# A recommendation tower: the block products of four blocks of a quad computed in one burst, in three PSUM banks

## The edit

A gram is now four blocks, all of a quad, so there are 32 bursts in place of 64. Blocks 0 to 2 of the quad go to `g_ps` (lower 64 rows) and `x1_ps` (upper 64), block 3 with both halves to `f_ps`; the second matmul into `f_ps` waits for the first. The gram of a quad stands at slot 7 of the next quad's second block, where the transposes of the scalars stand too. ScalarE copies the three banks at three places: `f_ps` at the gram's slot, `x1_ps` two slots later, `g_ps` four slots later. From the fifth quad on the transposed scalars are put into `f_ps`. The copy of the common factor into `f_ps` moves from slot 16 to slot 18 of the quad before, the first pair's multiplication from slot 20 to slot 21, and layer 3 begins at slot 34 in place of 29. With `GB` at 4 there are also eight `x2` buffers in place of four.

```diff
--- before.py
+++ after.py
@@ -101,7 +101,7 @@
 GATHERS_AT = [min((QUADS - 2) * EACH, 3 + int(_t * EACH / JB) + min(int(_t / 2), EACH - 3)) for _t in _times]
 
 
-FRONT = {"first": (-24,), "pair": (-20, -13, -6, 2), "layer1": (1, 3, 5, 7, 8, 10, 11), "scalars": (17,),
+FRONT = {"first": (-22,), "pair": (-19, -13, -6, 2), "layer1": (1, 3, 5, 7, 8, 10, 11), "scalars": (17,),
          "ec": (17,), "x1_high": (12,), "x1_low": (13,), "z1": (14,)}
 FRONT_OF_2 = {"first": (1,), "pair": (3, 6, 9, 11), "layer1": (9, 11, 13, 15, 17, 19, 20), "scalars": (4,),
               "ec": (5,), "x1_high": (21,), "x1_low": (22,), "z1": (23,)}
@@ -117,18 +117,26 @@
               "ec": ((2, 1),), "x1_high": ((2, 10),), "x1_low": ((3, 0),), "z1": ((3, 2),)}
 FRONTS = {2: FRONT_OF_2, 3: FRONT_OF_3, 4: FRONT_OF_4}
 
-GB = 2
+
+GB = JB
 GRAMS = BLOCKS // GB
 HALF = P // 2
 HB = BB // 2
-TURNED_AT = GB * HB * M1
+
+GRAM_STEPS = [(0, 3, "f", 0), (1, 0, "x1", 0), (0, 0, "g", 0), (1, 1, "x1", 1), (0, 1, "g", 1), (1, 2, "x1", 2),
+              (0, 2, "g", 2), (1, 3, "f", 1)]
+
+TURNED_AT = 2 * HB * M1
+TURNED_IN_G = 4
 MERGE_AT, MERGE_LATE_AT = 1, 4
 
-GRAM_PLACES = [(GB * n + 3, 7) for n in range(GRAMS - 1)]
-GRAM_PLACES[0:2] = (4, 6), (6, 9)
+GRAM_PLACES = [(GB * (n + 1) + 1, 7) for n in range(GRAMS - 1)]
+GRAM_PLACES[0] = (GB + 2, 9)
 GRAM_AT = {at: n for n, at in enumerate(GRAM_PLACES)}
-
-L3_FROM, L3_PARTS = 29, 14
+GRAM_TAKEN_AT = {divmod(b * CHUNKS + u + later, CHUNKS): (n, part)
+                 for n, (b, u) in enumerate(GRAM_PLACES) for part, later in enumerate((0, 2, 4))}
+
+L3_FROM, L3_PARTS = 34, 14
 Z_AFTER = L3_FROM + L3_PARTS
 
 
@@ -250,6 +258,12 @@
         y_dve = [bank(f"y_dve{i}") for i in range(YD)]
         x1_ps, g_ps, f_ps = bank("x1_ps"), bank("g_ps"), bank("f_ps")
         k1_banks = [*y_act, *y_dve]
+        gram_banks = {"g": g_ps, "x1": x1_ps, "f": f_ps}
+
+        def turned_of(v):
+            bank = g_ps if UNITS[v][0] < TURNED_IN_G else f_ps
+            return bank[:, TURNED_AT:TURNED_AT + JB * M]
+
         mlp_banks = [*y_act, *y_dve, x1_ps, f_ps]
 
 
@@ -269,11 +283,13 @@
         scalars_turned, l1_step, ya_ready, yd_ready = (
             sem("scalars_turned"), sem("l1_step"), sem("ya_ready"), sem("yd_ready"))
         g_done, z3_done, mlp_done = sem("g_done"), sem("z3_done"), sem("mlp_done")
+        f_lower_done = sem("f_lower_done")
 
         k1h_ready, k1_copied, first_copied, ec_ready, x1h_ready = (
             sem("k1h_ready"), sem("k1_copied"), sem("first_copied"), sem("ec_ready"), sem("x1h_ready"))
         scaled_ready, g_out, z_out, mlp_out, split_high = (
             sem("scaled_ready"), sem("g_out"), sem("z_out"), sem("mlp_out"), sem("split_high"))
+        f_out = sem("f_out")
 
         k0_ready, k1l_ready, ebd_cleared, pair_ready = (
             sem("k0_ready"), sem("k1l_ready"), sem("ebd_cleared"), sem("pair_ready"))
@@ -475,22 +491,22 @@
 
         @block.tensor
         def _(pe):
-            def wait_g_ps(scalars_before, grams_before, parties_before):
-
-                pe.wait_ge(ec_ready, scalars_before)
-                if grams_before:
-                    pe.wait_ge(g_out, grams_before)
-                if parties_before:
-                    pe.wait_ge(z_out, parties_before)
+            def wait_turned(v, at):
+
+                pe.wait_ge(ec_ready, v)
+                grams = grams_before(at)
+                if grams:
+                    pe.wait_ge(g_out, grams)
+                if UNITS[v][0] >= TURNED_IN_G:
+                    pe.wait_ge(pair_ready, len(PAIRS) * (v + 1))
 
             def scalars(v):
                 n, at, cols = UNITS[v]
                 pe.wait_ge(first_in[lane(v, 2)], loaded_count(v))
                 if v:
-                    grams = grams_before(place("scalars", 0, v))
-                    wait_g_ps(v, grams, sum(end < GB * grams for end in ENDS))
+                    wait_turned(v, place("scalars", 0, v))
                 for j in range(at // P, (at + cols) // P):
-                    ins = nc.tensor.transpose(g_ps[:, TURNED_AT + j * M:TURNED_AT + (j + 1) * M], rotated[n % 2][0:M, FIRST, j * P:(j + 1) * P],
+                    ins = nc.tensor.transpose(turned_of(v)[:, j * M:(j + 1) * M], rotated[n % 2][0:M, FIRST, j * P:(j + 1) * P],
                                               ident[0:M, 0:M])
                 ins.then_inc(scalars_turned, 1)
 
@@ -532,25 +548,36 @@
                 pe.wait_ge(x2_ready, last + 1)
                 pe.wait_ge(placed[last // JB % 2], placed_count(last // JB))
                 at = GRAM_PLACES[n] if n < len(GRAM_PLACES) else (BLOCKS, 0)
-                wait_g_ps(1 + sum(at > place("scalars", 0, v) for v in range(1, len(UNITS))), n, PARTY_OF_BLOCK[GB * n])
+
+                pe.wait_ge(ec_ready, 1 + sum(at > place("scalars", 0, v) for v in range(1, len(UNITS))
+                                             if UNITS[v][0] < TURNED_IN_G))
+                if n:
+                    pe.wait_ge(g_out, n)
+                if PARTY_OF_BLOCK[GB * n]:
+                    pe.wait_ge(z_out, PARTY_OF_BLOCK[GB * n])
+
                 units = 1 + sum(at > place("layer1", GROUPS - 1, v) for v in range(1, len(UNITS)))
                 assert units == 1 + sum(at > place("layer1", 0, v) for v in range(1, len(UNITS)))
                 pe.wait_ge(z1_out, units)
-                for i in range(GB):
-                    b = GB * n + i
-                    for half, bank in enumerate((g_ps, x1_ps)):
-                        rows, samples = slice(half * HALF, (half + 1) * HALF), slice(half * HB, (half + 1) * HB)
-                        ins = nc.tensor.matmul(bank[:, i * HB * M1:(i + 1) * HB * M1], x2[b % (2 * GB)][rows, :],
-                                               ebd[b // JB % 2][rows, b % JB, samples, :].rearrange("p b m -> p (b m)"),
-                                               start=True, stop=True)
+                units = 1 + sum(at > place("pair", len(PAIRS) - 1, v) for v in range(1, len(UNITS)))
+                assert units == 1 + sum(at > place("first", 0, v) for v in range(1, len(UNITS)))
+                pe.wait_ge(pair_ready, len(PAIRS) * units)
+                for half, j, name, k in GRAM_STEPS:
+                    b = GB * n + j
+                    if (name, half) == ("f", 1):
+                        pe.wait_ge(f_lower_done, n + 1)
+                    rows, samples = slice(half * HALF, (half + 1) * HALF), slice(half * HB, (half + 1) * HB)
+                    ins = nc.tensor.matmul(gram_banks[name][:, k * HB * M1:(k + 1) * HB * M1], x2[b % (2 * GB)][rows, :],
+                                           ebd[b // JB % 2][rows, b % JB, samples, :].rearrange("p b m -> p (b m)"),
+                                           start=True, stop=True)
+                    if (name, half) == ("f", 0):
+                        ins.then_inc(f_lower_done, 1)
                 ins.then_inc(g_done, 1)
 
             def layer3(i, first_field, end_field):
                 samples = PARTIES[i][1] * BB
                 if first_field == 0:
                     pe.wait_ge(g_out, ENDS[i] // GB)
-                    at = GRAM_PLACES[ENDS[i] // GB - 1] if ENDS[i] < BLOCKS else (BLOCKS, 0)
-                    pe.wait_ge(ec_ready, 1 + sum(at >= place("scalars", 0, v) for v in range(1, len(UNITS))))
                     if i == 0:
                         pe.wait_ge(k2_in, 16)
                 for m in range(first_field, end_field):
@@ -616,6 +643,11 @@
                 act.wait_ge(first_in[lane(v, 2)], loaded_count(v))
                 if v:
                     act.wait_ge(pair_ready, len(PAIRS) * v)
+                    here = place("first", 0, v)
+                    taken = sum(at < here for at, (gram, part) in GRAM_TAKEN_AT.items() if part == 0)
+                    if taken:
+                        act.wait_ge(f_out, taken)
+                    act.wait_ge(ec_ready, 1 + sum(place("ec", 0, w) < here for w in range(1, len(UNITS))))
                 nc.scalar.copy(f_ps[0:GP, 0:cols], rotated[n % 2][0:GP, FIRST, at:at + cols]).then_inc(first_copied, 1)
 
             def take_scalars(v):
@@ -627,7 +659,7 @@
                     act.wait_ge(acc_step, block_count(JB * (n - 3) - 1))
                     act.wait_ge(placed[n % 2], placed_count(n - 4))
                 first, end = at // P, (at + cols) // P
-                nc.scalar.copy(ec[n % 4][:, first:end, :], g_ps[:, TURNED_AT + first * M:TURNED_AT + end * M]
+                nc.scalar.copy(ec[n % 4][:, first:end, :], turned_of(v)[:, first * M:end * M]
                                .rearrange("p (j m) -> p j m", m=M))\
                     .then_inc(ec_ready, 1)
 
@@ -649,16 +681,23 @@
                                                ACT.Copy, scale=ec[n % 4][:, j, m:m + 1])
                 ins.then_inc(scaled_ready, 1)
 
-            def take_gram(n):
+            def take_gram(n, part):
+
                 act.wait_ge(g_done, n + 1)
                 i = PARTY_OF_BLOCK[GB * n]
```

(21 more changed lines are left out.)

## What the kernel has to compute

```python
def _L0_rec_ref(x0, k0, k1, k2):
    x = x0
    outputs = []
    for k in (k0, k1, k2):
        x = jnp.einsum('bhd,bmd,ohm->bod', x, x0, k)
        outputs.append(jnp.sum(x, axis=-1))
    return jnp.concatenate(outputs, axis=1)
e = jnp.stack([tbl_0[ids[:, 0]], ..., tbl_39[ids[:, 39]]], axis=1)
z = _L0_rec_ref(e, L0_rec_k0, L0_rec_k1, L0_rec_k2)
z = z.reshape(z.shape[0], -1)
h = jnp.concatenate([z, dense_ctx], axis=1)
h = jnp.maximum(h @ W_top1 + b_top1, 0.0)
h = jnp.maximum(h @ W_top2 + b_top2, 0.0)
y = h @ W_top3
```

## Baseline

| what | value |
|---|---|
| time, median of 3 runs | 1303.62 us (1301.01 to 1304.93) |
| time of the profiled execution | 1300.99 us |
| its span | 1299.3 us, mean granted TensorE clock 0.996 |
| TensorE (PE) busy | 1259.5 us, 97% |
| VectorE (DVE) busy | 1014.6 us, 78% |
| GpSimd (POOL) busy | 970.1 us, 75% |
| ScalarE (ACT) busy | 869.1 us, 67% |
| chain that ended last | PE 90%; POOL 3%; DVE 2%; DMA 2%; issue 1%; ACT 1% |
| DMA | mean 62 GB/s |

### Profiler output for the unedited kernel

The page is one execution under the profiler, slowest core; times in us unless marked ns, Lnnn a source line. Parts: engine busy times, 40 slices in busy tenths (PEclk is TensorE's granted clock), DMA queues, the critical chain, the costliest instruction groups (busy, mean ns, idle before and its releaser), DMA issues.

```text
span 1299.3 us, 20745 instructions
## 1 busy us (share of the span) xinstructions
PE 1259.5 (97%) x5498; PEld 939.3 (72%) x5498; DVE 1014.6 (78%) x2940; ACT 869.1 (67%) x2839; POOL 970.1 (75%) x842
## 2 busy tenths in 40 slices
PE   2999999999999999999999999999999999999978
PEld 1676777777787777777787777777777777877766
DVE  4888888888758888888847888888856888678843
ACT  4666777777547777777747777777745777577832
POOL 7878898888758888888847888888856888655700
PEclk9999999999999999999999999999999999999989
DMA  6423632222321222333321333332213332220100
GB/s 177 100 66 85 171 71 47 50 63 66 70 69 32 52 63 67 70 70 70 70 54 18 70 71 70 70 67 66 50 31 69 71 68 55 41 49 3 45 1 1
DMA packets 130175, 81.17 MB, mean 62 GB/s; under 512 B 91192, under 2 KB 98872, under 8 KB 129929
## 3 DMA queue, kind: packets, MB, share of 16 engines
q1 hardware_dynamic: 119666, 77.08, 24.6%
q0 software_dynamic: 10240, 2.64, 2.8%
q10 hardware_dynamic: 150, 0.12, 0.0%
HBM read 73.23 MB, written 3.94 MB: 59 GB/s over the span
## 4 chain that ended last, share of the span: by engine, by line
PE 90%; POOL 3%; DVE 2%; DMA 2%; issue 1%; ACT 1%; SPq 0%; POOLq 0%; ACTq 0%; DVEq 0%
PE x_ps L505 14%; PE y_dve L526 11%; PE y_dve L527 11%; PE y_act L526 11%; PE y_dve L528 10%; PE y_act L527 10%; PE y_act L528 10%; PE g_ps L557 6%; PE g_ps L543 3%; POOL e L428 2%; POOL partial L468 1%; DVE partial L771 1%; DMA rotated<-e_rows 1%; PE x_ps L543 1%; DVE x L783 1%
## 5 line engine op out<-in xcount | busy, mean ns | idle before, releaser
L648 ACT ACTIVATE scaled<-y_act,ec 128x128 f32<-128x128 f32 x2556 | 731.9, 372 | 368.1 <-PE y_act L528 367.1
L771 DVE SCALAR_TENSOR_TENSOR partial<-y_dve,ec,partial 128x128 f32<-128x128 f32 x2544 | 699.2, 339 | 226.2 <-PE y_dve L528 207.4
L468 POOL TENSOR_TENSOR partial<-partial,scaled 128x512 f32<-128x512 f32 x383 | 495.7, 1294 | 99.3 <-ACT scaled L648 72.7
L428 POOL DMA_INDIRECT e<-in_table,ids_all x320 | 306.6, 958 | 56.4 <-issue 23.3
L526 PE MATMUL y_dve<-k1h,x1h 128*128 128x512 f32 x641 | 324.3, 506 | 1.2 <-DVE x1l L744 1.0
L526 PE MATMUL y_act<-k1h,x1h 128*128 128x512 f32 x639 | 282.4, 442 | 1.2 <-issue 1.2
L527 PE MATMUL y_dve<-k1l,x1h 128*128 128x512 f32 x641 | 251.3, 392 | 0.0
L528 PE MATMUL y_dve<-k1h,x1l 128*128 128x512 f32 x641 | 250.2, 390 | 0.0
L527 PE MATMUL y_act<-k1l,x1h 128*128 128x512 f32 x639 | 249.8, 391 | 0.0
L528 PE MATMUL y_act<-k1h,x1l 128*128 128x512 f32 x639 | 249.1, 390 | 0.0
L468 POOL TENSOR_TENSOR partial<-scaled 128x512 f32<-128x512 f32 x128 | 165.7, 1294 | 109.3 <-ACT scaled L648 101.6
(11 more groups left out here) (137 smaller groups left out, 638.0 us busy)
## 6 DMA issues: line engine op xcount, KB each, us to landing
rotated<-e_rows SPq DMA_DIRECT2D x93, 560.0 KB
rotated<-e_rows SPq DMA_DIRECT2D x93, 80.0 KB
e<-in_table,ids_all POOLq DMA_INDIRECT x320, 6.4
ebd<-ec SPq DMA_DIRECT2D x256, 10.0 KB
G<-in_k_t SPq DMA_DIRECT2D x5, 512.0 KB, 5.5
k<-in_k_t SPq DMA_DIRECT2D x1, 2560.0 KB, 16.2
e_rows<-e SPq DMA_DIRECT2D x31, 80.0 KB, 2.4
e_rows<-e SPq DMA_DIRECT2D x31, 40.0 KB, 2.8
```

The costliest lines, as they stand in the source:

```text
L428: pool.indirect_dma_start(e[n % 3][:, g * D:(g + 1) * D], None, table, bass.IndirectOffsetOnAxis(ap=ids_all[:, n, g:g + 1], axis=0))\
L468: nc.gpsimd.tensor_tensor(into, first, scaled[:, i % RING, :], ALU.add).then_inc(sum_step, 1)
L648: ins = nc.scalar.activation(scaled[:, i % RING, k * P:(k + 1) * P], y_act[i % YA][:, k * P:(k + 1) * P], ACT.Copy, scale=ec[n % 4][:, j, ...
L771: nc.vector.scalar_tensor_tensor(out=into, in0=y_dve[i % YD][:, k * P:(k + 1) * P], scalar=ec[n % 4][:, j, m:m + 1], in1=into if c else su ...
```

## Measured

New time over old: 1.0063, so slower.

The changed kernel took 1311.43 us (median of 5 runs, 1309.21 to 1313.02) against 1303.62 us: a ratio of 1.0063, 95% interval 1.0051 to 1.0076, so it is slower by about 8 us. The forecast was 1300.5 us, between 1292 and 1308. The profiled execution of the changed kernel took 1309.65 us.

What follows compares the result with a forecast made beforehand. TensorE, busy 97% of the span, was taken to bound the kernel. A gain of 12.5 us less 9 us of stalls less 1 us of tail, given as some 3 us, led to 1300.5 us, between 1292 and 1308.

Steps and rivals of the forecast that it cites:

- The gain of a dropped burst: TensorE, one burst entry fewer per quad: about 0.4 us each, 31 times, about 12.5 us gross gain.
- ScalarE's lag: ScalarE after the larger burst: two copies of 492 elements at 0.7 us, lag 0.7 us, about what two banks bear.
- both engines' stalls together: TensorE waiting for VectorE and ScalarE, partly overlapping: 0.3 us per quad, 9 us given back.
- VectorE's stall: Where the dropped burst gave VectorE a pause: TensorE wants a bank before its release and stalls some 0.25 us.
- the release of the bank: Delay near 0.1 us after VectorE frees the first chunk's bank at about 718.45, wanted by TensorE at 718.31.
- The tail, 1 us: End of the kernel, with a last gram of four blocks and larger copies: 1 us longer.
- The other outcome that was named: Strongest way to slower: ScalarE's lag and the wait within the burst cost 0.7 us per quad, 1311 us; slower had chance 0.18.
- a wait inside the burst: Within the larger burst on TensorE: with ScalarE's lag it costs 0.7 us per quad in the slower outcome.

## Afterwards

### Why the kernel became slower where a small gain was forecast

**The main cause.** The larger burst's copies made ScalarE late, and TensorE stood still for it. Per quad the dropped burst saved TensorE 0.33 us, and a new stall of 0.49 us for ScalarE followed the larger burst: the time from one quad to the next (the period) became 35.79 us against 35.65. With the third of the gram's copies moved from four slots after the gram to eight, that stall went (7.6 us of waiting down to 1.1) and a stall of about 0.3 us for VectorE stood in its stead, period 35.63. With the second, third and fourth of VectorE's four pair multiplications of a quad put later as well, both were gone: period 35.27 us, and the kernel took 0.9962 of the time before (0.9950 to 0.9974). With only the third and fourth put later the stall had stayed, so it is the second, which VectorE had done ahead of the late chunk. So neither engine's busy share (66% and 77%) was the limit. The banks of layer 2 were: TensorE was held each time at a bank that had not been read out yet. The 8.4 us by which the span grew are 3.2 us of the steady part, where the run without the two stalls gained 11.0, 1.85 us of the start and 3.3 us of the tail. Of the 11 us between the forecast and the measured time about 6 lie in the steady part and about 2 each in the start and the tail (estimates from these stretches).

**The gain of a dropped burst, 0.4 us per quad, 12.5 us in all: right in kind, a little large.** The single burst cost 0.95 us. The one that is left, with the transposes, takes 1.96 us where that of two blocks took 1.34 us (from the transposes to the next chunk's second matmul), so 0.95 - 0.62 = 0.33 us is saved. That it is real is shown by the run without the two stalls: its steady part is 11.0 us shorter than before (1015.11 us against 1026.07), of which 1.1 us belong to the later multiplications, as the kernel before with the same move shows (1025.00 us).

**ScalarE's lag: foreseen, but too small; this is the step that failed.** The prediction gave each copy of 492 elements 0.7 us, the lag 0.7 us, "about what two banks bear", and both engines' stalls together 0.3 us per quad, 9 us in all. A copy costs 0.83 us, the lag was 0.9 us, and the stall of ScalarE alone was 0.49 us. That two banks bear 0.7 us no row showed; a lag of 0.9 us with a stall of 0.49 speaks for about 0.5 (an estimate). The copy was sized as if a fixed share of it were saved by merging. The rows did not bear that out: copies of 328 elements followed one another after 0.52 us, and 0.52 times 492 over 328 is 0.78 us. In the changed kernel the copy of 328 elements is followed by the next operation after 0.53 us and that of 492 after 0.83, so 164 more elements cost 0.30 us. Per quad the copies out of the three banks take 0.53 + 0.83 + 0.84 = 2.2 us; before, four copies of 0.52 to 0.60 us took about the same. Four into three saved ScalarE next to nothing, and all of it came in one stretch in place of two.

The Trainium skill, Perfetto Trace Analysis, section Optimizing Scalar/DVE Operations, says that grouping into larger operations can improve throughput if the engine is saturated, and that where ScalarE or VectorE is not saturated but causes bubbles elsewhere, breaking up instructions may let work complete sooner. This trace agrees with the condition: ScalarE was busy 66% of the span, the grouping gave it no time back, and its larger pieces, behind two chunks in a row, went with the bubble. No run broke the copies up; placing them further apart removed it.

**VectorE's stall: named rightly, but not in the changed kernel.** The prediction put 0.25 us at the first chunk behind the place where the second burst had been. It came at that chunk, with 0.26 to 0.34 us, but only once ScalarE's stall was gone. The prediction's 0.1 us for the release of the bank was not the whole: the weight load began 0.05 us after it, and the next step took 0.10 us more than usual. While ScalarE stalls TensorE for 0.49 us, VectorE catches up: the changed kernel has no stall at that chunk, and with VectorE's third and fourth multiplications put later but the copies left where they were, the period stayed at 35.79 us. The stalls do not add: the larger one hides the other, and removing the larger one alone gave 0.16 us per quad of its 0.49 us.

**The tail, 1 us, and the start, nothing: both too small.** They grew by 3.3 and 1.85 us. In the tail layer 3 begins 5.0 us after the last gram in place of 2.8 us; with the last gram parted in two it was 2.8 us again. The tail was then only 1.4 us shorter, as layer 3 began earlier and so ran for 4.4 us in place of 2.8 at a granted clock of 0.50 (1.2 GHz), to which it had fallen while TensorE waited for VectorE ahead of the last gram. Ahead of the last gram the changed kernel's tail is 1.7 us longer than before. By the trace two larger bursts take 1.2 us more there, one dropped burst gives 1.0 us back, and three stalls for ScalarE take 1.5 us; no run changed these alone. For the start, to which the prediction gave no term, the trace shows a wait of 1.1 us for VectorE and one of 0.34 us for ScalarE that were not there before; what else makes it up the runs did not settle.

**The other outcome that was named, and the sum.** As the strongest way to a slower kernel the prediction named ScalarE's lag and a wait inside the burst, 0.7 us per quad, 1311 us. The time came out there, but by another sum, so that match is luck: 0.49 us per quad, and the start and the tail. Nor are the prediction's own sums exact: 12.5 less 9 less 1 is 2.5 and not 3 us, and 0.7 in place of 0.3 us per quad gives about 1313 us. The wait between the two matmuls into one bank cost little: in the trace the burst has four more steps of 0.14 us, about 0.55 us of the 0.62 us by which it grew.

The Trainium skill, Perfetto Trace Analysis, section Optimization Strategy, says that consistent bubbles on the engine that should be saturated can mean that there is not enough SBUF or PSUM for the next tile. The trace agrees: both stalls here repeat once per quad without layer 3, on an engine that is busy 96% of the span, and TensorE stood at a `y_act` bank when ScalarE was 0.9 us behind, though not when it was 0.5 us behind. No run gave it another bank.

### What to carry to other kernels

A burst on the bounding engine is also a pause for the engines that empty its banks: when bursts are merged, count for each of those engines its work between two pauses, chunk by chunk, against the lag that its banks bear, and not its busy share. Stalls of two engines in one stretch did not add here, and removing the larger uncovered the smaller, so the value of a merged burst shows only when both are gone (here -0.38 us per quad, after +0.14 and -0.02; 0.05 of it are the later multiplications). Merging copies saved nothing here, where their time went with the elements; scale from the rows of the same copy before taking a fixed cost off.

### What was not expected of the hardware

ScalarE's copies of gram products from PSUM into `G` cost about 2 ns for each further element: by their lengths, 0.74 us for 328 and 1.08 for 492 elements, it is 2.0 ns for each of the 164 more, and 1.8 ns by the time to the next operation, 0.53 and 0.83 us. The conversion of 512 contiguous elements out of `x1_ps` takes 0.60 us, less than the copy of 328. The copies into `G` write neighbouring elements far apart, which may be the reason; no run changed it. And a chunk that waits for its bank paid more than the wait: in the run with only the third copy put later, the weight load was held until VectorE's release at about 723.69 us and began at 723.74, and the next matmul came 0.33 us after the first in place of 0.23.
